# Selection products on 32-row slices, and the last head group split by queries

### What is the reference?

```python
q_c, q_r = cq @ wqc + bqc, rope(x @ wqr + bqr)
k_c, k_r = ckv @ wkc + bkc, rope(x @ wkr + bkr)
q = gelu(concat([q_c, q_r])).reshape(b, s, 16, 16)    # k likewise, v = ckv @ wv + bv
scores = einsum('bhqd,bhkd->bhqk', q, k) / 4
attn = softmax(where(causal, -inf, scores))
x = x + einsum('bhqk,bhkd->bhqd', attn, v) @ wo + bo
# before and after it: x = x + 0.5 * sum over experts of mask * (layernorm(x) @ We + be)
# with mask = softmax(router logits) > 0.5
```

### What does the change do?

Two things are changed. First, a selection product takes only the 32 partitions that hold the two heads of its stack. The two stacks of a head group are computed side by side, from neighbouring slices of 32 partitions, into banks 2 and 3, and one ScalarE instruction of 128x1024 moves both out. The selection matrix shrinks to one per kind and part. The ring of three banks, which stacks and values products shared, is gone: the stacks have banks 2 and 3 (the next group's products wait for the one copy), the values bank 4, and the early maxima banks 5, 6, 7. The number of selection products stays 80.

Second, head group 3 is handled in two parts: queries 0 to 383 with key tiles 0 to 11, one to a unit, then queries 384 to 511 with all 16 key tiles, four to a unit of up to 512 columns. Each part has its own fold, turn and store of maxima. The steps of the output tiles are given out only when no maxima and no turns are left.

```diff
-PAIRED = [(0,)] + [(j, NT - j) for j in range(1, NT // 2)] + [(NT // 2,)]
-UNITS = [PAIRED] * (G - 1) + [[(j,) for j in range(NT)]]
-FIRST_UNIT = [len(UNITS[0]) * g for g in range(G)]
+LATE = QT - 1
+Unit = namedtuple("Unit", "pieces lo hi bounds")
+PARTS = [(g, range(QT)) for g in range(G - 1)] + [(G - 1, range(LATE)), (G - 1, range(LATE, QT))]
+LAST = len(PARTS) - 1
+
+
+def alone(j, end):
+
+    return Unit([(j, OWN * j, OWN * j, end - OWN * j)], OWN * j, end, (OWN * j, OWN, 1))
+
+
+def paired(j, i):
+
+    return Unit([(j, OWN * j, OWN * j, Q - OWN * j), (i, 0, OWN * i, Q - OWN * i)], 0, Q, (0, OWN * j, 2))
+
+
+def four(first):
+
+    begin = [max(OWN * j, LATE * P) for j in range(first, first + TPB)]
+    pieces = [(first + n, n * P, c0, Q - c0) for n, c0 in enumerate(begin)]
+    return Unit(pieces, 0, pieces[-1][1] + pieces[-1][3], (0, P, TPB if first == LATE * TPB else 0))
+
+
+UNITS = [[alone(0, Q)] + [paired(j, NT - j) for j in range(1, NT // 2)] + [alone(NT // 2, Q)]] * (G - 1)
+UNITS += [[alone(j, LATE * P) for j in range(LATE * TPB)], [four(TPB * n) for n in range(QT)]]
+FIRST_UNIT = [sum(len(units) for units in UNITS[:s]) for s in range(len(PARTS))]
 SHARED = (4, 5, 7)
-SHARED_EARLY = (3, 6, 7)
-RING_BANKS = (2, 4, 5)
-STACKS = G * PAIRS
+SHARED_EARLY = (5, 6, 7)
+STACK_BANKS = 2
+VALUE_BANK = 4
+ROW_GROUP = 2 * HD
...
+def part_of(step):
+
+    return step[1] if step[0] == "m_fold" else next(s for s, (g, tiles) in enumerate(PARTS) if g == step[1] and step[3] in tiles)
...
-    ring, early = [], []
+    early = []
...
             run("act", ("vg", *step[1:]), ended, 0.64)
-            ring.append(("vg", *step[1:]))
+            value_free = done["vg", *step[1:]]
         elif kind == "sel":
-            _, r, z, p = step
-            ga = 4 * z + p
-            run("act", ("evac", r, ga), ended, 0.64)
-            ring.append(("evac", r, ga))
+            _, r, g = step
+            run("act", ("evac", r, g), ended, 1.05)
+            stack_free = done["evac", r, g]
...
-    for g in range(1, G):
-        later += [e for e in max_steps(g, range(QT)) if e not in begun_early] + [("m_fold", g)]
+    for s, (g, tiles_of) in enumerate(PARTS):
+        if s:
+            later += [e for e in max_steps(g, tiles_of) if e not in begun_early] + [("m_fold", s)]
...
-        if not later:
+        if not later and not turns:
             stage()
 
-    def values(g, u):
-        order.append(("pv", g, u))
-        fill(width(UNITS[g][u]) * 2 / 1200 + 0.1)
+    def values(s, u):
+        order.append(("pv", s, u))
+        fill(width(UNITS[s][u]) * 2 / 1200 + 0.1)
         if outputs:
             order.append(outputs.pop())
-        if g == G - 1 and u % TPB == TPB - 1:
-            order.append(("t_out", u // TPB))
-            tiles.append((clock["pe"] + TILE_STAGES[0][1], 0, u // TPB))
-        elif g < G - 1 and u == len(UNITS[g]) - 1:
-            order.append(("o_out", g))
-            outputs.append(("o_turn", g))
+        last = u == len(UNITS[s]) - 1
+        if s == LAST - 1 and u % TPB == TPB - 1 or s == LAST and last:
+            a = LATE if s == LAST else u // TPB
+            order.append(("t_out", a))
+            tiles.append((clock["pe"] + TILE_STAGES[0][1], 0, a))
+        elif s < G - 1 and last:
+            order.append(("o_out", s))
+            outputs.append(("o_turn", s))
...
-            select = sbe("select", [P, 2, 2, PAIRS * 2, P], F32R)
+            select = sbe("select", [P, 2, 2, P], F32R)
+            halves = sbe("halves", [P, 2, 2, HD])
+            folded = sbe("folded", [P, 2, HD])
...
-                            pool.tensor_copy(select[:, kind, low, :, at:at + HD], heads[:, :, e, :]).then_inc(s_later, 1)
+                            pool.tensor_copy(select[:, kind, low, at:at + HD], folded[:, e, :]).then_inc(s_later, 1)
...
                 elif e[0] == "sel":
-                    _, r, z, p, bank, _ = e
-                    ga = 4 * z + p
-                    act.wait_ge(bs["sel_mm"], count_stacked(r, ga))
+                    _, r, g = e
+                    act.wait_ge(bs["sel_mm"], count_stacked(r, g))
+                    of, to = psum[:, STACK_BANKS:STACK_BANKS + PAIRS, :], slice(g * PAIRS, (g + 1) * PAIRS)
                     if r:
-                        act.activation(ks[:, ga, (r - 1) * BLK:r * BLK], psum[:, bank, :], ACT.Identity, bias=ones_row[:, :]
+                        act.activation(ks[:, to, (r - 1) * BLK:r * BLK], of, ACT.Identity, bias=ones_row[:, :]
                                        ).then_inc(bs["stacked"], 1)
                     else:
-                        act.copy(qs[:, ga, :], psum[:, bank, :]).then_inc(bs["stacked"], 1)
+                        act.copy(qs[:, to, :], of).then_inc(bs["stacked"], 1)
...
-                pe.wait_ge(bs["stacked"], count_stacked(c + 1, ga))
+                pe.wait_ge(bs["stacked"], count_stacked(c + 1, g))
...
                 elif e[0] == "sel":
-                    _, r, z, p, bank, last_step = e
+                    _, r, g = e
+                    z = g // 2
                     pe.wait_ge(bs[f"l{z}"], r + 1)
-                    if r == z == p == 0:
+                    if r == g == 0:
                         pe.wait_ge(ff["owned"], 2)
-                    ring_read(pe, last_step)
+                    after(pe, bs["stacked"], G * r + g)
                     for low in range(2):
-                        last = pe.matmul(psum[:, bank, :], select[:, int(r > 0), low, p, :], part[:, z, low, :],
-                                         start=(low == 0), stop=(low == 1))
+                        for p in range(PAIRS):
+                            at = ROW_GROUP * (PAIRS * (g % 2) + p)
+                            rows = slice(at, at + ROW_GROUP)
+                            last = pe.matmul(psum[:, STACK_BANKS + p, :], select[rows, int(r > 0), low, :], part[rows, z, low, :],
+                                             start=(low == 0), stop=(low == 1))
                     last.then_inc(bs["sel_mm"], 1)
...
                 elif e[0] == "scores":
-                    _, g, u, p = e
-                    ga, unit = g * PAIRS + p, UNITS[g][u]
+                    _, s, u, p = e
+                    ga, unit = PARTS[s][0] * PAIRS + p, UNITS[s][u]
                     if u == 0 and p == 0:
-                        pe.wait_ge(c_mst[g], 16 * MSTORES)
-                    after(pe, c_exp, count_scores(g, u, p) - 2)
-                    for j, at, c0, w in pieces(unit):
+                        pe.wait_ge(c_mst[s], 16 * MSTORES)
+                    after(pe, c_exp, count_scores(s, u, p) - 2)
+                    first, apart, bounds = unit.bounds
+                    for n, (j, at, c0, w) in enumerate(unit.pieces):
                         for x in range(2):
                             rows = slice(HALF * x, HALF * (x + 1))
-                            pe.matmul(psum[:, 2 * p + x, at:at + w], ks[rows, ga, j * P:(j + 1) * P], qs[rows, ga, c0:Q],
-                                      start=(j == unit[0]), stop=False)
-                    for x in range(2):
+                            last = pe.matmul(psum[:, 2 * p + x, at:at + w], ks[rows, ga, j * P:(j + 1) * P], qs[rows, ga, c0:c0 + w],
+                                             start=(n == 0), stop=(not bounds and n == len(unit.pieces) - 1))
+                    for x in range(2 if bounds else 0):
                         rows, bank = slice(HALF * x, HALF * (x + 1)), 2 * p + x
-                        if len(unit) == 2:
-                            part_of = psum[:, bank, 0:2 * OWN * unit[0]].rearrange("p (x w) -> p x w", x=2)[:, :, 0:OWN]
-                            bound = mask_right[rows, :].unsqueeze(1).to_broadcast([HALF, 2, OWN])
+                        if bounds > 1:
+                            part_in = psum[:, bank, 0:bounds * apart].rearrange("p (x w) -> p x w", x=bounds)[:, :, 0:OWN]
+                            bound = mask_right[rows, :].unsqueeze(1).to_broadcast([HALF, bounds, OWN])
                         else:
-                            part_of = psum[:, bank, OWN * unit[0]:OWN * unit[0] + OWN]
+                            part_in = psum[:, bank, first:first + OWN]
                             bound = mask_right[rows, :]
-                        last = pe.matmul(part_of, mask_left[rows, :], bound, start=False, stop=True)
+                        last = pe.matmul(part_in, mask_left[rows, :], bound, start=False, stop=True)
                     last.then_inc(c_scores, 1)
                 elif e[0] == "pv":
-                    _, g, u = e
-                    n = FIRST_UNIT[g] + u
-                    if u == 0:
+                    _, s, u = e
+                    g, n = PARTS[s][0], FIRST_UNIT[s] + u
+                    if u == 0 and s < LAST:
                         after(pe, c_osb, g)
-                    if g == G - 1 and u:
+                    if s == LAST - 1 and u:
                         after(pe, c_osb, G - 1 + u // TPB)
```

(53 more changed lines are left out.)

96 lines of the change are left out of this document (51 added, 45 removed).

### Where does the old version spend its time?

How to read it: one execution, slowest core, us unless ns; L and a number is a source line. 1 busy time by engine, 2 the same in 40 slices (tenths; PEclk the granted TensorE clock), 3 DMA queues, 4 the chain that set the end, 5 groups by cost and what they waited for, 6 DMA issues and landing times.

```text
span 295.5 us, 4914 instructions; the slowest of 8 cores (289.6 to 295.5 us)
## 1 busy us (share of the span) xinstructions
PE 253.4 (86%) x1733; PEld 147.1 (50%) x1733; DVE 195.3 (66%) x514; ACT 144.6 (49%) x230; POOL 51.8 (18%) x99
## 2 busy tenths in 40 slices
PE   0477479697999999998999799999998899989995
PEld 0354258472445454554655354554554345656673
DVE  2838979674338586669799777998995002346874
ACT  2473310202687666855666463656557787522100
POOL 2640662313633313300000000000000001011000
PEclk9995559999999999977599957999999999999999
DMA  5798400000212000000000000000000000000000
GB/s 160 182 283 215 158 0 2 1 3 4 83 59 71 2 0 0 1 3 2 0 2 0 4 0 3 0 2 2 2 2 2 3 3 0 2 0 2 18 33 20
DMA packets 7593, 9.85 MB, mean 33 GB/s; under 512 B 1445, under 2 KB 5678, under 8 KB 7566
## 3 DMA queue, kind: packets, MB, share of 16 engines
q1 hardware_dynamic: 7470, 9.24, 11.0%
q0 software_dynamic: 96, 0.26, 0.4%
HBM read 8.91 MB, written 0.52 MB: 32 GB/s over the span
## 4 chain that ended last, share of the span: by engine, by line
PE 68%; DVE 15%; issue 6%; DMA 4%; ACT 3%; POOL 1%; SPq 1%; DVEq 0%; ACTq 0%; POOLq 0%
PE psum L1082 13%; PE psum L1190 10%; PE psum L1258 7%; PE psum L1132 7%; PE psum L1168 6%; PE psum L1104 3%; PE psum L1111 3%; PE psum L1122 3%; PE psum L1029 3%; DMA xs<-x_dram 3%; DVE pmax L1495 2%; DVE unread_max L1498 2%; PE psum L1036 2%; DMA qs<-mrow 2%; PE psum L1116 2%
## 5 line engine op out<-in xcount | busy, mean ns | idle before, releaser
L898 ACT ACTIVATE prob<-psum 128x1024 f32<-128x1024 f32 (+15 forms) x86 | 70.7, 846 | 45.8 <-PE psum L1178 45.1
L1495 DVE TENSOR_REDUCE pmax<-psum 128x1 f32<-128x512 f32 x96 | 61.1, 684 | 12.1 <-PE psum L1082 12.1
L1082 PE MATMUL psum<-ks,qs 64*128 64x512 f32 x160 | 61.8, 533 | 5.3 <-DVE pmax L1498 2.5
L1498 DVE CUSTOM_DVE_ANT_0 unread_max<-psum,mask_q 128x512 f32<-128x512 f32 x64 | 41.7, 686 | 12.0 <-PE psum L1082 11.8
L1168 PE MATMUL psum<-qs,ks 64*128 64x192 f32 (+15 forms) x256 | 43.3, 347 | 4.4 <-DMA qs<-mrow 3.6
L1082 PEld LDWEIGHTS psum<-ks,qs 64*128 64x128 f32 x160 | 25.1, 204 | 29.4 <-issue 27.0
L1190 PE MATMUL psum<-prob,vg 128*17 128x512 f32 (+15 forms) x512 | 39.7, 414 | 0.0
L1168 PEld LDWEIGHTS psum<-qs,ks 64*128 64x128 f32 x256 | 28.7, 204 | 15.8 <-ACT prob L898 6.2
L1132 PE MATMUL psum<-part,select 128*128 128x512 f32 x80 | 25.5, 446 | 0.0
L1258 PE MATMUL psum<-wet_r,ks 128*128 128x512 f32 x96 | 25.2, 407 | 0.0
L885 ACT ACTIVATE ks<-psum,ones_row 128x512 fp32r<-128x512 f32 x32 | 20.4, 686 | 7.4 <-PE psum L1132 7.4
(11 more groups left out here) (179 smaller groups left out, 338.8 us busy)
## 6 DMA issues: line engine op xcount, KB each, us to landing
trig<-trig_dram SPq DMA_DIRECT2D x5, 512.0 KB, 3.4
xs<-x_dram SPq DMA_DIRECT2D x4, 512.0 KB, 7.5
wet_s<-wet_dram SPq DMA_DIRECT2D x4, 512.0 KB, 8.1
x_own<-x_dram SPq DMA_DIRECT2D x4, 128.0 KB, 6.9
out<-x_own SPq DMA_DIRECT2D x4, 128.0 KB, 1.7
wr_s<-wr_dram SPq DMA_DIRECT2D x1, 256.0 KB
mask_q<-mask_q_dram SPq DMA_DIRECT2D x1, 256.0 KB, 6.7
wo_s<-wo_dram SPq DMA_DIRECT2D x1, 256.0 KB, 6.6
```

What stands on the lines that cost most here:

```text
L898: act.activation(prob[:, n % NPB, 2 * p:2 * p + 2, c0:Q], psum[:, 2 * p:2 * p + 2, c0:Q], ACT.Exp, scale=SCALE).then_inc(c_exp, 1)
L1082: pe.matmul(psum[:, slot.bank, :], qs[rows, ga, a * P:(a + 1) * P], ks[rows, ga, c * BLK:(c + 1) * BLK], start=True, stop=True).then_inc(c ...
L1495: dve.reduce_max(best, psum[:, slot.bank, :], AX_X).then_inc(c_read, 1)
L1498: dve.tensor_tensor_reduce(out=unread_max[:, slot.n % 2, :], in0=psum[:, slot.bank, :], in1=mask_q[:, :], scale=1.0, scalar=LOWEST, op0=AL ...
```

### What were the times without the change?

| what | value |
|---|---|
| median of 3 runs | 297.33 us (296.92 to 298.47) |
| the profiled execution, its span on the slowest core (3) | 297.62 us, 295.5 us |
| busy on core 3: PE, DVE, ACT, POOL | 253.4, 195.3, 144.6, 51.8 us |
| selection products, L1132 | 80 of 128x512, 25.5 us busy, mean 446 ns |
| copies of one stack out of PSUM, 128x512, L885 | 32, mean 686 ns |
| maxima on DVE, L1495 and L1498 | 96 of mean 684 ns, and 64 of mean 686 ns |
| exponentials of 128x1024 within 98 to 165 us, L898 | 16, mean 1025 ns |
| second expert layer, L1258 | 96 products, 25.2 us busy |
| granted clock in 136 to 144 us, in 168 to 176 us, in 192 to 296 us | 0.51, 0.64, 1.00 |

### What happened to the run time?

Run time went up by 4.6%.

The changed kernel takes 313.66 us (median of 4, 309.38 to 315.08) against 297.12 us; the ratio is 1.046, 95% interval 1.035 to 1.058. Its profiled execution took 314.46 us, with a span of 312.4 us on the slowest core.

What follows compares the result with a forecast made beforehand. It took PE as the block stage's bound, VectorE and PE as both nearly full in attention up to 224 us. 297.3 - 5 (selections) + 1 (waits for evictions) - 4 (split, net) = 289.3 us, range 284.5 to 295 us.

Steps and rivals of the forecast that it cites:

- the effect on the clock: Whole kernel: the prediction has no term for the granted clock, in its sum or in its way to 299 us.
- A pair of 32-row selections costs 0.43 us of chain: Block stage: a pair takes 0.43 us in place of 0.56, times 40 pairs, 5 us less; at full rate nearer 11.
- Each stack group waits for the previous copy: Block stage: cycle of about 2.1 us, filled by maxima, projections and values; 1 us charged for what they don't fill.
- The joined copy takes 1.03 us: Block stage: one eviction of 1.03 us replaces two of 0.69 us, freeing ScalarE, which isn't the limit.
- The split moves 16 maxima: Attention: 11 us of VectorE and 3.4 us of PE move to VectorE's idle stretch after 224 us; 7 us credited.
- A unit waits about 0.7 us for a maximum: Attention up to 224 us: each unit waits about 0.7 us for a maximum, VectorE and PE both nearly full.
- What comes back later: After 224 us: 3.4 us of maxima products and 2.8 us for 12 more pieces; PE's idle time absorbs about 3 us.
- The strongest way to the other side: Late second-part maxima (PE waits 4 us), 4 us last-stage gaps, banks eat selections' gain: 299 us; slower by over 0.5%: 0.07.

Runs made afterwards that it cites:

- the split alone: Kernel before with only head group 3 in two parts by queries; selections at full height, ring of three banks, a copy per stack: 302.69 us, ratio 1.012.
- Slices alone: Kernel before with only each selection product cut to its 32 partitions; ring of three banks, copies, order and undivided head group 3 kept: 311.30 us, ratio 1.039.
- the selections' half: Changed kernel with head group 3 in one part as before; 32-row selections, two stacks side by side and one copy kept: 308.70 us, ratio 1.036.

### Why was the prediction wrong?

Forecast were 289.3 us (284.5 to 295) and a gain; measured were 313.7 us and a loss of 4.6% (interval 3.5 to 5.8%).

**The main cause is TensorE's granted clock.** From the first projection of the block stage to the last expert product, a core was at 1.2 GHz for 10 us before and for 56 us after (medians of the profiled executions), and this stretch grew by 15.1 us. Within one execution, cores whose clock was low for longer took longer by 0.25 to 0.39 us for each microsecond at the low level, by which estimate 13.6 of the 15.1 us are the clock's. Waits that come with the single pair of banks add to it (5.9 us on a core with full-height products whose clock stayed high), and the shorter selections take up to 9.4 us off.

What lowers it first is the height of the selection products. With nothing changed but 128 rows to 32 in these, in the same order and banks, the kernel took 311.3 us instead of 298.4 us, and a core was at the low level for 44 us. There the clock fell although PE was busy 2.00 of 2.00 us, after 4 us of 32-row selections and 64-row maxima; with full-height products it had stayed at 2.4 GHz. With everything else of the change kept, 32-row products issued twice took 1.13 us for a group, and the kernel took 325.2 us; with full-height ones a group took the same 1.13 us and the kernel 314.4 us, with 38 us at the low level instead of 56. At the low level the changed kernel's four selections took 1.22 us and not 0.66 us, and a pair of maxima 0.77 us and not 0.43 us, so the saving was lost on everything near it. This is the step that failed: the prediction put the effect on the clock at nothing, without a reason; all its durations were taken from rows at the high level, although the profile before had stretches at 0.51 and 0.64.

The Trainium skill, TensorE: Matmul & The Clock Gate, section "What's actually happening", says that the low clock is the default state and that the engine's activity releases it. These traces agree in that the clock fell when the same time of PE held fewer rows at work; how the chip counts activity they do not show. The same page, section "HAM oscillation — how this bites in real kernels", looks for falls at idle gaps of PE. Here the clock also fell at 83.5 us of core 0, with the narrow products issued twice, behind 4 us with a single gap of 0.14 us, and the measurement decides.

Point by point:

- "A pair of 32-row selections costs 0.43 us of chain, as a 64-row pair does; 5 us less." The mechanism was right and the size too small: two on different slices took 0.33 us (four in 0.66 us, eight in 1.13 us), 9.4 us less at the high level. The Trainium skill, same page, part "Packing small matmuls — row/col tiling", has products on different row groups run at the same time; the trace agrees. What failed is that this work comes off the end. The block stage grew from 68.5 to 73.8 us.
- "Each stack group waits for the previous copy; I charge 1 us." Too small. With full-height products, one pair of banks and one copy, and the clock high until 142 us, the block stage took 74.4 us on one core, 5.9 us more than with the ring of three banks. PE was idle 6.5 us longer: 3.3 us for the copies, 1.1 us more for VectorE's maxima, and 2.2 us because the fold and turn of head group 0's maxima now stand behind the last selections, with nothing between them. I had reasoned that projections, values and maxima would fill the wait; in the last round the projections and values are used up. Where the clock fell too it was 79 us.
- "The joined copy takes 1.03 us." It took 1.11 us, two single ones 1.37 us. This was near, and of no weight.
- "The split moves 16 maxima, 11 us of VectorE, into the idle stretch; credit 7 us." This step failed outright: nothing was moved. The order takes up a maximum wherever its model has VectorE free, so those of the second part still stood ahead of the first part's scores (on core 0 with the split alone the last was done at 223.1 us, the scores began at 226.2 us), and the stretch up to there became 0.7 us shorter. I read from the diff that the second part's maxima could come later and did not ask what would make them. The credit was also above what the stage had to give. "A unit waits about 0.7 us for a maximum" is a piece of the chain, and PE did other work in most of it; in the whole attention of the kernel before, core 3, PE was busy for 84.4 of 91.9 us and idle for VectorE's maxima for 3.2 us, eleven times 0.3 us. With the 3.4 us of maxima products that is 6.6 us at most, and only if every such wait had gone:

```profile
PE psum L1082 <- DVE pmax L1495: 2.0, 7, 0.3
PE psum L1082 <- DVE pmax L1498: 1.2, 4, 0.3
```

- "What comes back later: 3 us net of what idle time absorbs." It was 2.0 us, made up otherwise: no maxima came back, and idle time absorbed nothing (2.7 us of it against 2.6 before). PE was busy 2.0 us longer, with the scores for 1.4 us more (guessed were 1.2), with the values for 0.8 us more, and with output products that a fall of the clock at the start of the second part made slower. On a core whose clock fell there for 20 us instead of 3, another 6.7 us went. The split alone took 302.7 us.
- "The strongest way to the other side: 299 us." Of what it named, the waits for the pair of banks were real. The wait for the second part's maxima was not, since these were turned 19 us before its scores, and neither were the gaps in the last stage: with the split alone PE was idle as long as before from the first scores of the last head group on. That 299 us is nearer to the measured time than 289.3 us is luck: neither has the clock in it.

The two halves don't add up by parts. Slices alone cost 13 us, the pair of banks with its copy and its order 11.8 us on top of the split, and both together in the selections' half only 10.5 us. With slices the clock was down before 130 us on all eight cores, with the pair of banks and full-height products on five, and once down it stays down into the first units of attention, near 146 us in the changed kernel; a second cause has little left to lower. This is read from the traces and was not tried. The selections' half also lengthened attention by 6.6 us: 9 us more at the low level, 2.8 us by 0.30 us for each, and 3.1 us in which PE waited longer for stored maxima (6.7 against 3.6 us), whose turns stand closer to the scores that need them, since two maxima fewer are begun in the block stage.

Open: why the clock falls at a given head group's start on some cores and not on others of the same kernel. And no run held the clock up by other means under the narrow products, so the share of 13.6 us is an estimate and not a measurement. An order that fills the wait after the fold was not tried either.

### What carries over to other kernels?

Before PE work is taken out of a stage, read the granted clock over it and ask what would still hold it up: here products of full height, three quarters of their rows multiplying zeros, kept a PE-bound stage at 2.4 GHz, and quarter-height ones in their place cost 13 us. Price each buffer that is given up in the last round of a stage, where the work that used to fill the wait is gone. A piece of the chain is not a wait of the engine: what a faster releaser can give back is the engine's idle time, 3.2 us in all of attention here. Where an order is made by a model, look in the order itself for whether the work that a split makes movable has moved; and count the new seam, since on eight cores the one whose clock falls at it sets the time.

### What did the runs show that I had not expected?

- The clock fell with PE busy in 2.00 of 2.00 us, at 110 us on core 7 of the kernel with slices alone, and at the same point of the order on all eight cores. Short waits are hidden in such a row, but with the narrow products issued twice the clock also fell behind 4 us with one gap of 0.14 us.
- More work was hardly slower: the changed kernel with full-height products has about 9 us more of PE work and took 314.4 us against 313.7 us (ratios 1.054 and 1.046, with intervals that overlap).
- A pair of 32-row products of 512 columns took 0.33 us of chain with two pairs in a row and 0.28 us with four (eight in 1.13 us), as long as one full-height product; a lone pair of 64-row ones took 0.43 us. All overlap, and all are at the high level.
